# Row maxima as a row by VectorE transpositions and a DMA, in a transformer layer

**Profiler page.** One profiled execution on the slowest core, in us unless ns is written; L12 is line 12 of the kernel. 1 busy time (PEld: TensorE's weight loads), 2 busy tenths in 40 slices (PEclk: granted clock), 3 DMA queues, 4 the chain that ended last, 5 costly groups with the idle time before them and its releaser, 6 DMA issues.

```text
span 560.8 us, 7724 instructions
## 1 busy us (share of the span) xinstructions
PE 523.9 (93%) x2324; PEld 398.1 (71%) x2324; DVE 404.6 (72%) x1158; ACT 417.6 (74%) x729; POOL 132.3 (24%) x160
## 2 busy tenths in 40 slices
PE   5788998998998978999999999999999999999993
PEld 3456666666665656888887888888888888888782
DVE  3676687686686946867967967976977877876744
ACT  3276767767764558897897887887987988888862
POOL 5223542543543202011211201202202102112021
PEclk9999999999999979999999999999999999999997
DMA  6630000000000000000000000000000000000001
GB/s 189 234 97 2 2 1 0 1 2 0 1 1 1 0 3 2 0 0 20 19 0 19 3 15 19 0 19 19 0 19 19 0 19 19 0 19 19 0 20 38
DMA packets 19096, 11.75 MB, mean 21 GB/s; under 512 B 897, under 2 KB 17666, under 8 KB 19074
## 3 DMA queue, kind: packets, MB, share of 16 engines
q1 hardware_dynamic: 19074, 11.48, 6.8%
HBM read 7.28 MB, written 4.19 MB: 20 GB/s over the span
## 4 chain that ended last, share of the span: by engine, by line
PE 83%; DVE 7%; POOL 3%; ACT 3%; issue 2%; DMA 1%; POOLq 0%; SPq 0%
PE ps_h L1172 41%; PE ps_yt L1004 9%; PE ps_g L1172 5%; PE ps_y L1172 5%; PE ps_u L1172 5%; PE ps_prep L950 3%; PE ps_prep L1017 3%; PE ps_s L986 2%; PE ps_s L988 2%; PE ps_max L966 2%; POOL w_lo L362 2%; DVE row_max L684 1%; PE ps_max L972 1%; DVE max_junk L680 1%; PE ps_y L1222 1%
## 5 line engine op out<-in xcount | busy, mean ns | idle before, releaser
L1172 PE MATMUL ps_h<-h_hi,w_hi 128*128 128x512 f32 x512 | 204.5, 399 | 1.7 <-ACT h_full L542 1.1
L1172 PE MATMUL ps_h<-h_lo,w_hi 128*128 128x512 f32 x512 | 202.2, 395 | 0.0
L1172 PEld LDWEIGHTS ps_h<-h_hi,w_hi 128*128 128x128 f32 x512 | 96.2, 188 | 25.8 <-DVE h_lo L789 1.7
L1172 PEld LDWEIGHTS ps_h<-h_lo,w_hi 128*128 128x128 f32 x512 | 96.3, 188 | 22.0
L356 POOL TENSOR_TENSOR ln_rstd<-ln_var,minus_half 128x8 f32<-128x8 f32 (+1 forms) x19 | 27.9, 1468 | 246.8 <-DVE ln_var L250 246.8
L783 DVE SCALAR_TENSOR_TENSOR h_full<-ps_u,scales,gate 128x512 f32<-128x512 f32 x64 | 47.7, 748 | 48.8 <-ACT gate L531 48.7
L1004 PE MATMUL ps_yt<-probs,xa 128*128 128x512 f32 (+1 forms) x192 | 78.3, 504 | 2.9 <-POOL probs L345 2.8
L542 ACT ACTIVATE h_full<-ps_h,scales 128x512 f32<-128x512 f32 x64 | 44.1, 689 | 31.1 <-PE ps_h L1172 22.6
L435 ACT ACTIVATE probs<-ps_s 128x512 f32<-128x512 f32 (+1 forms) x96 | 45.5, 493 | 24.7 <-PE ps_s L988 23.7
L794 DVE TENSOR_TENSOR h_lo<-h_full,h_hi 128x512 fp32r<-128x512 f32 x64 | 44.0, 702 | 17.8 <-ACT h_hi L547 17.8
L799 DVE TENSOR_TENSOR h_lo<-h_full,h_hi 128x512 fp32r<-128x512 f32 x64 | 43.6, 685 | 16.8 <-ACT h_hi L558 16.8
(11 more groups left out here) (111 smaller groups left out, 936.7 us busy)
## 6 DMA issues: line engine op xcount, KB each, us to landing
out_dram<-x_sb SPq DMA_DIRECT2D x16, 256.0 KB, 2.3
x_sb<-x_dram SPq DMA_DIRECT2D x7, 512.0 KB, 3.7
w_raw<-w_mlp_t_dram SPq DMA_DIRECT2D x1, 2816.0 KB, 12.0
x_sb<-x_dram SPq DMA_DIRECT2D x2, 256.0 KB, 3.1
w_basis<-w_basis_dup_t_dram SPq DMA_DIRECT2D x1, 64.0 KB, 3.1
w_v_sb<-w_v_dram SPq DMA_DIRECT2D x1, 64.0 KB
w_o_sb<-w_o_t_dram SPq DMA_DIRECT2D x1, 64.0 KB
w_vx<-b_v_dram SPq DMA_DIRECT2D x1, 0.5 KB
```

Source lines behind the costliest of these rows:

```text
L1172: ins = pe.matmul(bank, w[:, chunk, cols], h[:, k, :], start=(k == 0 and n == 0), stop=(k == len(weights) - 1 and n == len(passes) - 1))
```

**Timings so far.**

| what | value |
|---|---|
| median of 3 runs (lowest, highest) | 560.94 us (558.56, 563.17) |
| the profiled execution, its span in the trace | 562.68 us, 560.8 us |
| TensorE busy, share of the span | 523.9 us, 93% |
| VectorE, ScalarE, GpSimd busy | 404.6, 417.6, 132.3 us |
| TensorE busy in the stretch from 90 to 140 us | 46.32 of 50.00 us |
| first score product of one batch, and of the next | starts at 117.53 us, and at 139.25 us |
| first attending product after the former, in the chain of waits | starts at 121.04 us |
| last max score product before the latter, in the chain of waits | ends at 135.79 us |

**Computes.**

```python
latent = hidden_states @ W_basis.T                                   # (8, 1024, 64)
v = hidden_states @ W_v.T + b_v
scores = jnp.einsum('bqr,bkr->bqk', latent, latent) * (1.0 / math.sqrt(R))
causal = jnp.tril(jnp.ones((T, T), dtype=bool))
scores = jnp.where(causal[None, :, :], scores, -jnp.inf)
att = jax.nn.softmax(scores, axis=-1)
y = jnp.einsum('bqk,bhkd->bhqd', att, v)
out = y @ W_o.T + b_o
...
h = jax.nn.silu(_tlin(x, w1_w, w1_s)) * _tlin(x, w2_w, w2_s)
h = jax.nn.gelu(_tlin(h, h1_w, h1_s), approximate=False)
h = jax.nn.gelu(_tlin(h, h2_w, h2_s), approximate=False)
return _tlin(h, w3_w, w3_s)
```

**Modification.** For batches 1 to 7 VectorE turns the maxima by four 32x32 transpositions into 8 partitions by 128 and a DMA of SyncE writes them into the row; the first batch keeps TensorE and ScalarE. The last row of the stationary operand is -1 instead of 1, so the row is stored without a change of sign. The order of the lists also changes: in the step, the latents come first on TensorE, the last max scores lie earlier, attending product 1 follows product 0, and products 10 and 11 lie ahead of the second group of transposes; on VectorE the layer norm statistics of `b+2` at the head of a step become those of `b+3` at its end; on GpSimd `rstd1` goes to the end of the step, and the weights' low parts too. Two projections go to `ps_max` instead of `ps_prep`.

```diff
+                sp.wait_ge(max_joined, b + 1)
+                row = lat_hm[b % 2][R:R + 1, :].bitcast(F32).rearrange("o (t p) -> o t p", p=P)
+                sp.dma_start(row, row_max_t[0:NT, :]).then_inc(max_row_ready, 16)
...
+            rstd1(2)
             for b in range(B):
+                if b + 1 < B:
+                    copy_hm(b + 1, 0)
                 if b > 0:
                     causal(b, 0)
                     causal(b, 1)
-                if b + 2 < B:
-                    rstd1(b + 2)
-                elif b + 2 == B:
-                    rstd_both(0)
-                if b > 0:
                     causal(b, 2)
                     causal(b, 3)
                 if b + 1 < B:
-                    copy_hm(b + 1, 0)
                     copy_hm(b + 1, 1)
                 if b > 0:
                     rstd_post(b - 1)
                 causal(b, 4)
-                for k in w_at[b]:
-                    lo_weights(k)
                 causal(b, 5)
                 causal(b, 6)
                 causal(b, 7)
+                for k in w_at[b]:
+                    lo_weights(k)
+                if b + 3 < B:
+                    rstd1(b + 3)
+                elif b + 3 == B:
+                    rstd_both(0)
...
             for b in range(B):
                 n = b + 1
+                if n < B:
+                    round_lat(n, 0)
                 if b > 0:
                     exp(b, 0)
+                if n < B:
+                    round_lat(n, 1)
+                if b > 0:
                     exp(b, 1)
-                    copy_o(b - 1, 2, 0)
-                    copy_o(b - 1, 3, 1)
+                    copy_o(b - 1, 2, ps_max[:, 0, :] if n < B else ps_prep[:, 0, :])
+                    copy_o(b - 1, 3, ps_max[:, 1, :] if n < B else ps_prep[:, 1, :])
...
+                if n < B:
+                    copy_yt(b, 1)
+                if b + 2 < B:
+                    copy_xt(b + 2, 1)
                 for k in w_at[b]:
                     hi_weights(k)
...
+                    for k in range(QUADS):
+                        s = slice(k * Q, (k + 1) * Q)
+                        ins = v.transpose(row_max_t[:, s], row_max[s, 0, :])
+                    ins.then_inc(max_joined, 1)
...
                 n = b + 1
+                lo_lat(n, 0)
                 if b + 2 < B:
-                    ln1_stats(b + 2, 0)
-                    ln1_variance(b + 2, ln1_stats(b + 2, 1))
-                else:
+                    ln1_scale(b + 2)
+                if b > 0:
+                    last = post_stats(b - 1, range(2, NG))
+                lo_lat(n, 1)
+                take_max(n, 0, 1)
+                if b > 0:
+                    post_variance(b - 1, last)
+                take_max(n, 2, 3, 4, 5)
+                take_max(n, 6, 7, 8, 9, 10, 11)
+                join_max(n)
+                post_stats(b, range(0, 2))
+                if b > 0:
+                    add_x1(b - 1)
+                if b + 3 < B:
+                    ln1_stats(b + 3, 0)
+                    ln1_variance(b + 3, ln1_stats(b + 3, 1))
+                elif b + 3 == B:
...
+                latents(n, 0)
+                latents(n, 1)
                 if b > 0:
                     scores(b, 0)
                     scores(b, 1)
-                    pe.wait_ge(xt_ready, HALVES * n + 1)
-                    project(b - 1, 2, 0)
-                    pe.wait_ge(xt_ready, HALVES * n + 2)
-                    project(b - 1, 3, 1)
+                    project(b - 1, 2, ps_max[:, 0, :])
+                    project(b - 1, 3, ps_max[:, 1, :])
                     scores(b, 2)
                     scores(b, 3)
-                    latents(n, 0)
                     attend(b, 0)
-                    latents(n, 1)
+                    attend(b, 1)
                     scores(b, 4)
-                    attend(b, 1)
-                    scores(b, 5)
                     attend(b, 2)
                     attend(b, 3)
...
                 scores(b, 10)
-                max_scores(n, 8)
+                max_scores(n, 11)
                 scores(b, 11)
-                max_scores(n, 9)
                 attend(b, 9)
-                max_scores(n, 10, 11)
                 if b + 2 < B:
                     pe.wait_ge(o_ready, NG * b + 1)
                     transpose_x(b + 2, 0)
-                pe.wait_ge(max_joined, n + 1)
-                lay_max(n, 0, ps_max)
-                lay_max(n, 1, ps_max)
+                attend(b, 10)
+                attend(b, 11)
                 if b + 2 < B:
                     pe.wait_ge(o_ready, NG * b + 2)
                     transpose_x(b + 2, 1)
-                attend(b, 10)
-                attend(b, 11)
```

More of the change, by code:

```diff
@@ L56, in layer_kernel @@
     NG = NT // OT
+    Q = 32
+    QUADS = P // Q
     W1, W2, WH1, WH2, W3 = 0, 1, 2, 2 + KC, 2 + 2 * KC
@@ L77, in layer_kernel @@
         mask_own = sb("mask_own", [P, BANK], BF16)
+        row_max_t = sb("row_max_t", [Q, P])
         max_junk = sb("max_junk", [P, 2, BANK], BF16)
@@ L121, in layer_kernel @@
             lat_hm = [sb(f"lat_hm{p}", [R + 1, T], F32R, one) for p in range(2)]
-            row_max = sb("row_max", [P, 2, NT], F32, one)
+            row_max = sb("row_max", [P, 2, 32], F32, one)
         with ExitStack() as two:
@@ L189, in layer_kernel @@
         max_row_done = sem("max_row_done")
+        first_row_ready = sem("first_row_ready")
         max_row_ready = sem("max_row_ready")
@@ L283, in _, with move_max_row @@
                     sp.dma_start(w_raw[:], w_mlp_t.rearrange("(k p) n -> p k n", p=P)).then_inc(w_mlp_loaded, 16)
+            def move_max_row(b):
+                sp.wait_ge(max_joined, b + 1)
+                row = lat_hm[b % 2][R:R + 1, :].bitcast(F32).rearrange("o (t p) -> o t p", p=P)
+                sp.dma_start(row, row_max_t[0:NT, :]).then_inc(max_row_ready, 16)
+            for b in range(B - 1):
+                move_max_row(b + 1)
             sp.dma_start(scales[:], s_mlp).then_inc(s_loaded, 16)
@@ L318, in _ @@
                                        base=BANK - P, pattern=[[-1, BANK]], channel_multiplier=1))
-            st.then(pool.memset(lat_l1[0][R:R + 1, :].bitcast(F32), 1.0))
-            pool.memset(lat_l1[1][R:R + 1, :].bitcast(F32), 1.0).then_inc(consts_ready, 1)
+            st.then(pool.memset(lat_l1[0][R:R + 1, :].bitcast(F32), -1.0))
+            st.then(pool.memset(row_max[:], 0.0))
+            pool.memset(lat_l1[1][R:R + 1, :].bitcast(F32), -1.0).then_inc(consts_ready, 1)
             pool.wait_ge(consts_ready, 1)
@@ L412, in _, with normalise @@
         def _(act):
-            def normalise(b, tiles, h=1):
+            def normalise(b, tiles, h=1, last=True):
                 act.wait_ge(ln1_ready, ln1_nth(b, h))
@@ L418, in normalise @@
                                          ACT.Identity, bias=ln_bias[:, t:t + 1], scale=ln_rstd[:, t:t + 1])
-                ins.then_inc(xn_ready, 1)
+                if last:
+                    ins.then_inc(xn_ready, 1)
             def copy_xt(b, h):
@@ L440, in copy_yt, with copy_o @@
                 act.copy(yt_sb[:, h * BANK:(h + 1) * BANK], ps_yt[:, h, :]).then_inc(yt_copied, 1)
-            def copy_o(b, i, bank):
+            def copy_o(b, i, from_bank):
                 act.wait_ge(o_done, NG * b + i + 1)
@@ L446, in copy_o @@
                 act.copy(o_sb[b % 2][:, OT * i:OT * (i + 1), :],
-                         ps_prep[:, bank, 0:OT * (C + 1)].rearrange("p (t c) -> p t c", c=C + 1)).then_inc(o_ready, 1)
+                         from_bank[:, 0:OT * (C + 1)].rearrange("p (t c) -> p t c", c=C + 1)).then_inc(o_ready, 1)
             def copy_max_row(b, h, bank):
                 act.wait_ge(max_row_done, HALVES * b + h + 1)
-                act.mul(lat_hm[b % 2][R:R + 1, h * BANK:(h + 1) * BANK], bank[0:1, h, :],
-                        -1.0).then_inc(max_row_ready, 1)
+                act.copy(lat_hm[b % 2][R:R + 1, h * BANK:(h + 1) * BANK],
+                         bank[0:1, h, :]).then_inc(first_row_ready, 1)
             def hi_weights(k):
@@ L482, in _ @@
                 n = b + 1
+                if n < B:
+                    round_lat(n, 0)
                 if b > 0:
                     exp(b, 0)
+                if n < B:
+                    round_lat(n, 1)
+                if b > 0:
                     exp(b, 1)
-                    copy_o(b - 1, 2, 0)
-                    copy_o(b - 1, 3, 1)
+                    copy_o(b - 1, 2, ps_max[:, 0, :] if n < B else ps_prep[:, 0, :])
+                    copy_o(b - 1, 3, ps_max[:, 1, :] if n < B else ps_prep[:, 1, :])
                     exp(b, 2)
                     exp(b, 3)
-                if n < B:
-                    round_lat(n, 0)
+                if b + 2 < B:
+                    normalise(b + 2, range(0, 2), last=False)
                 exp(b, 4)
-                if n < B:
-                    round_lat(n, 1)
+                if b + 2 < B:
+                    normalise(b + 2, range(2, 4))
```

(102 more changed lines are left out.)

**After the run.** The kernel now needs 5.9% more time.

The changed kernel takes 592.57 us (median of 4 runs, 592.09 to 597.87) where the kernel before, timed beside it, takes 559.81 us. The ratio is 1.059, with a 95% interval of 1.055 to 1.063: it is slower by 33 us. The traces lie closer together, 590.4 against 560.8 us, because the traced execution of the kernel before is one of its longer ones (562.68 us).

The account below looks back on a forecast made before the run. TensorE was taken to bound the attention steps, with VectorE's step end and GpSimd's power, copy and mask deciding after the change: six steps of 23.2 us instead of 21.7. Sum: 561 + 9 - 2 (ends) + 4 (clock) = 572 us, range 556 to 584.

Parts of the forecast that it names:

- the wait: From the join of the maxima to the next first attending product: 9.2 us, where it came after 5.4 us before.
- the clock: TensorE in six attention steps: idling some 3 to 4 us in each lowers its clock, adding 4 us in all.
- one had the wrong sign: The first and last attention steps: they were to give back about 2 us of the loss.
- this path: VectorE's work after the join, about 6.2 us, then GpSimd's power (1.64), copy (1.04) and mask (0.3): 9.2 us.
- The step that failed: VectorE's work after the join: about 6.2 us, with the residual at 2.18 us as in the trace before.
- The work behind the wait: From first attending product to last max score 12.6 us instead of 14.75; the join follows 1.4 us later.
- The ends: The first and last attention steps: they give back about 2 us.
- The row: Four transpositions and a DMA, estimated 2.7 us, lie under attending products, transposes and latents, so that path should nearly close.
- one step of 21.7 us: Attention step of the kernel before, 139.25 - 117.53 us in its trace; six were to take 23.2 us each instead.

**Why the prediction was right in direction and too small.**

The forecast was 572 us, slower, with a range of 556 to 584; the kernel took 592.57. The main cause was named, but two of its terms were too small, the wait and above all the clock, and one had the wrong sign.

**The cause of the slowdown.** The change moves GpSimd's power for a later layer norm to the end of its step, ahead of the latents' copy and the diagonal masks of the next batch. The power waits for a variance that VectorE computes last in its step. So the mask, and with it TensorE's first attending product, comes 10.4 us after VectorE has joined the row maxima (mean of six steps) where it came after 5.45 us, and TensorE idles for it, 23.2 us in six waits. With the power alone put back behind the first two masks the kernel took 569.73 us instead of 592.57: 23 of the 33 us, as the slow clock behind the wait goes with it. The prediction had this path, with 9.2 us for it, from the durations in the trace before.

**The wait was sized at 9.2 us, and it is 8.8 to 11.5.** The step that failed took the residual on VectorE at 2.18 us and put nothing for what runs beside it. But the change also puts the low parts of the MLP weights on GpSimd where VectorE does the residual, and there its eight instructions took up to 3.20 us beside one weight chunk and 4.22 us beside two. With the weights put back alone the residual took 2.17 us, the wait was 9.2 us in the mean, as forecast, and the kernel took 584.57 us, 8.0 us less. So this term is 7 us of the miss, and even without it the kernel is over the forecast. The Trainium skill, GPSIMD Engine Reference, Key points, says that GpSimd shares its SBUF interfaces with VectorE and that they contend when a VectorE instruction has two SBUF inputs. The traces agree: the residual and the layer norm bias, with two such inputs each, were slowed (the bias from 0.16 to 1.02 us beside the latents' copy), and the statistics of x, with one input, took 0.27 us each beside the low parts as without them.

**The clock was sized at 4 us, and it costs 13.5.** This is the largest miss. The prediction saw an idle of 3.3 us before the MLP with slow products behind it, and added a guess for six such waits. In fact the 5 us behind the four longer waits (4.1 and 4.9 us) ran at a granted clock of 0.50 to 0.52, 1.2 GHz, and those behind the two shorter (2.2 and 3.0 us) at 0.67 and 0.66. With extra products in the waits, which left the masks as late (60.2 us from joins to products against 62.2) but kept the clock at 1.00, the kernel took 578.44 us, 14 less. In the traces the work behind the six waits took 81.1 us instead of 94.5. That trace is the fastest of four executions; by the medians, less the shorter waits and the shorter end, I estimate 10 us or a little more. The two levels fit the Trainium skill, TensorE: Matmul & The Clock Gate, What's actually happening, by which the idle state is the throttled one and activity releases it. The traces agree, with 0.50 behind the longer waits and 1.00 with products in them.

**The work behind the wait was sized well.** The forecast was 14.0 us from the first attending product to the next join. With the clock kept at 1.00 it was 13.5 us; in the changed kernel, with the slow clock, 15.8.

**The ends were to give back 2 us, and cost 1.3.** The start gains 2.7 us, as hoped. The last batch loses 5.0: it waits 2.11 us for the row's DMA, as nothing covers it there, and VectorE's check of the weights' low parts (6.01 us) starts 8.7 us after the join instead of 5.6 (the residual before it took 4.31 us beside two weight chunks, before 2.19), so that TensorE waits 2.46 us for it and then runs at the lower clock again.

The sum in the spans: +29.5 for the waits, -14.7 for the shorter rest at full clock (6 x 13.5 against 95.8), +13.5 for the clock, +1.3 for the ends, is 29.6 us, which is 590.4 - 560.8. The forecast had 11 us. The difference is 7.0 for the waits, 9.5 for the clock, 3.3 for the ends and 1.7 because one step of 21.7 us stood for six of 21.4 in the mean, less about 3 for the work behind the wait.

**The row, the change's name, was judged rightly.** It was to be hidden behind attending products, transposes and latents, and in the six steps the scores waited at most 0.4 us for it. The new order is needed for that: with the row alone changed and the old order kept, TensorE idled 2.4 to 2.6 us in each step for the DMA and the kernel took 574.48 us.

**What stays open.** With the power and the weights both put back the kernel still took 567.91 us, 7 over the kernel before. Its steps are 22.2 us instead of 21.4. In five of the six the weight load of the third max product is held for 1.25 us, because VectorE reads the first one only 10.7 us after the join, and these five are the longer ones; the sixth, without the hold, takes 20.9 us. TensorE also waits 5.4 us for masks there, before 1.5. Which part comes from the 0.84 us of transpositions, from the order of VectorE's list or from the masks was not separated.

**What to carry to other kernels.**

When an instruction is moved on an engine that is hardly busy (GpSimd, 23%), follow its input back: in an in-order list everything behind it inherits that wait, and a mask of 0.3 us then stops the engine that sets the time. Price a new idle of TensorE not by its length alone but with the slow stretch behind it, here 2.2 us more in the mean for waits of 2.2 to 4.9 us. Such a stretch is not sure to come: with the weights put back into the middle of the step, of two waits of 2.0 us one had a granted clock of 1.00 in the 5 us behind it and the other 0.50. And before work is moved, look at what the other engine of the pair VectorE and GpSimd does at the new place.

**What was not expected of the hardware.**

Which of the two engines pays for the overlap is not fixed. In four of five steps of the changed kernel VectorE's residual was slowed and GpSimd's weights hardly (1.48 us against 1.27 alone). The whole loss falls on one of the eight residual instructions for each chunk: it takes 1.37 us where its neighbours take 0.34. In the fifth step, and in four of five of the kernel with the power put back, it was the other way; here the timeline of a step of the kernel with the power put back:

```profile
116.64 2.17 DVE L748 SCALAR_TENSOR_TENSOR x_sb<-o_sb,post_rstd,x_sb 128x128 f32<-128x128 f32 x8
...
117.67 2.27 POOL L377 TENSOR_TENSOR w_lo<-w_raw,w_hi 128x512 fp32r<-128x512 f32 x1 [2.83 <-ACT w_hi L474]
```

There the residual kept its 2.17 us and the one weight chunk took 2.27 us; it ended 1.1 us after the last residual instruction. Either way about 1 us is lost for each chunk; what decides who loses it, these runs don't show.
